# Preparing the weights of a transformer layer on eight cores: direct bf16 slab loads and folds at other places in the order of work

## The edit

The slabs are loaded in bf16 by DMAs that GpSimd issues, each to a place of its own in tiles that set-up does not otherwise use (lnT3, PT, y_sb, q_sb, sq_sb, k_sb, v_sb), the 24 of c_attn_w once part of the feed-forward weights has arrived. The casts are gone. A fold takes two slabs into two PSUM banks, with two pairs of banks in turn, and one copy by ScalarE takes both out. Folds 0 to 7 stand behind the eight F1 pieces, folds 8 to 11 behind every second QK. The output's fold becomes eight pieces (CF) and two pieces for the constant row (CE), which fill the attention of tile 0. The loads of tile rows 4 and 5 no longer wait for the slabs.

```diff
--- before.py
+++ after.py
...
@@ -97,10 +97,11 @@
     if n == 0:
         o += [("T2", 2), ("ap2", 3), ("T2", 3)]
         for m in range(8):
-            o += [("fold", m), ("QK", m)] + ([("R", m - 1)] if m > 0 else [])
+            o += [("QK", m)] + ([("fold", 8 + (m - 1) // 2)] if m % 2 else []) + ([("R", m - 1)] if m > 0 else [])
             o += [("NQ",)] if m == 5 else []
-        o += [("fold", 8), ("R", 7), ("fold", 9), ("NK",), ("fold", 10), ("MB",), ("fold", 11)]
-        o += [("V", j) for j in range(4)] + [("fold", f) for f in range(12, 16)] + [("ceff",)]
+        o += [("V", 0), ("R", 7), ("V", 1), ("NK",), ("V", 2), ("MB",), ("V", 3)]
+        for m, k in enumerate([k for k in o if k[0] == "F1"]):
+            o.insert(o.index(k) + 1, ("fold", m))
     else:
         o += [("V", 0), ("T2", 2), ("ap2", 3), ("T2", 3)]
         o += [("QK", 0), ("QK", 1), ("R", 0), ("QK", 2), ("R", 1), ("QK", 3), ("R", 2), ("QK", 4), ("R", 3),
@@ -125,10 +126,15 @@
 
 
 
-TENSOR = {"F1": 8, "QK": 8, "V": 8, "F2": 8, "CP": 5, "R": 3, "T2": 4, "T3": 4, "NQ": 1, "NK": 1}
+TENSOR = {"F1": 8, "QK": 8, "V": 8, "F2": 8, "CP": 5, "R": 3, "T2": 4, "T3": 4, "NQ": 1, "NK": 1, "CF": 3, "CE": 12}
 VECTOR = {"st1": 6, "st2": 6, "st3": 6, "ap2": 3, "ap3": 3, "F1": 3, "QK": 6, "V": 3, "CP": 3, "F2": 3,
-          "NQ": 3, "NK": 4, "MB": 2}
+          "NQ": 3, "NK": 4, "MB": 2, "CF": 3, "CE": 6}
 PARTS = {"F1": 4, "QK": 4, "V": 4, "F2": 4, "CP": 2}
+
+
+def _project():
+
+    return [("CF", 0, g, h) for g in range(4) for h in range(2)] + [("CE", 0, 0), ("CE", 0, 1)]
 
 
 def _split(o):
@@ -189,6 +195,8 @@
     nt = seq // T
     ns = bpc * nt
     behind = [k for n in (_behind_of(s, nt, ns) if s >= 0 else []) for k in _behind(n)]
+    if s == 0:
+        behind = _project()
     fill = _split(_weave(_ahead(s + 1, ns) if s + 1 < ns else [], behind))
     if not 0 <= s < ns:
         return fill
@@ -326,7 +334,25 @@
     PT4 = PT.ap().rearrange("p (b r t) -> p b r t", b=2, r=4)
     PS3 = PS.ap().rearrange("p (b w) -> p b w", b=8)
     PSB4 = PSB.ap().rearrange("p (b d w) -> p b d w", b=8, d=8)
-    wb = PT
+    cpb = lnT3.bitcast(F32)
+
+    def slab(k):
+
+        if k < 2:
+            return lnT3[:, 1024 * k:1024 * k + 1024]
+        if k < 6:
+            return PT[:, 1024 * (k - 2):1024 * (k - 2) + 1024]
+        if k < 12:
+            return y_sb[:, 1024 * (k - 6):1024 * (k - 6) + 1024]
+        if k < 14:
+            return q_sb[:, 2048 + 1024 * (k - 12):2048 + 1024 * (k - 12) + 1024]
+        if k < 16:
+            return sq_sb[:, 1024 * (k - 14):1024 * (k - 14) + 1024]
+        if k < 24:
+            kv, i = (k_sb, k - 16) if k < 20 else (v_sb, k - 20)
+            return kv[:, 2048 + 1024 * i:2048 + 1024 * i + 1024]
+        kv, i = (k_sb, k - 24) if k < 28 else (v_sb, k - 28)
+        return kv[:, 3 * 2048 + 1024 * i:3 * 2048 + 1024 * i + 1024]
 
     def bank(i, hi=512):
         return PS[:, 512 * i:512 * i + hi]
...
@@ -398,16 +412,6 @@
             t = n % NT
             for dst, src in ((cos_sb, d_cos4), (sin_sb, d_sin4)):
                 sy.dma_start(out=dst[:], in_=src[:, T * t:T * t + T]).then_inc(*K.up("rope_in", n, 16))
-
-        def slab(k):
-            before = slab_use(k)
-            if before is not None:
-                K.wait_ge(sy, "sync", caster(before)[1], ("cast", before))
-            else:
-                K.wait_ge(sy, "sync", "dve_done", ("me", min(7, SLAB[k] - 3)))
-            src = d_wattn[128 * k:128 * k + 128, :] if k < 24 else d_cpT[128 * (k - 24):128 * (k - 24) + 128, :]
-            sy.dma_start(out=x_sb[:, 1024 * SLAB[k]:1024 * SLAB[k] + 1024], in_=src).then_inc(
-                *K.up("xin%d" % SLAB[k], ("slab", k), 16))
 
         sy.dma_start(out=x_sb[:, 11 * 1024:12 * 1024], in_=d_disha2).then_inc(*K.up("disha_in", 0, 16))
         sy.dma_start(out=consts[:], in_=d_consts).then_inc(*K.up("const_in", 0, 16))
@@ -422,15 +426,11 @@
         load_rope(0)
         K.wait_ge(sy, "sync", "dve_done", ("me", 0))
         load_x(3)
-        for k in range(32):
-            slab(k)
-        K.wait_ge(sy, "sync", "dve_done", "smalls")
-        sy.dma_start(out=r_sb[0:1, :], in_=d_cpb[:, 0:512]).then_inc(*K.up("cpb_in", 0, 16))
-        sy.dma_start(out=yraw[0:1, :], in_=d_cpb[:, 512:1024]).then_inc(*K.up("cpb_in", 0, 16))
-        last = {SLAB[k]: k for k in range(32)}
         for i in range(4, min(NXA, NSUB)):
-            K.wait_ge(sy, "sync", caster(last[i])[1], ("cast", last[i]))
+            K.wait_ge(sy, "sync", "dve_done", ("me", i - 3))
             load_x(i)
+        K.wait_ge(sy, "sync", "pe_done", ("fold", 0))
+        sy.dma_start(out=cpb[0:1, 0:1024], in_=d_cpb).then_inc(*K.up("cpb_in", 0, 16))
 
         def keep_x1(i):
             K.wait_ge(sy, "sync", "dve_done", ("ev", "F1", i // 4, i % 4, 1))
@@ -447,7 +447,7 @@
             if i >= NXC:
                 K.wait_ge(sy, "sync", "out%d" % s, i - NXC)
             else:
-                K.wait_ge(sy, "sync", caster(last[s])[1], ("cast", last[s]))
+                K.wait_ge(sy, "sync", "dve_done", ("me", min(7, s - 3)))
             K.wait_ge(sy, "sync", "out%d" % (i % NXA), i)
             sy.dma_start(out=xc(i), in_=x1_d[i]).then_inc(*K.up("xin%d" % s, i, 16))
 
@@ -519,10 +519,21 @@
             pool.tensor_scalar(bexp[:, 4 * (n % 2):4 * (n % 2) + 4], mroot[:], -1.0, None,
                                ALU.mult).then_inc(*K.up("pool_done", ("bexp", n)))
 
+        def load_slab(k):
+            src = d_wattn[128 * k:128 * k + 128, :] if k < 24 else d_cpT[128 * (k - 24):128 * (k - 24) + 128, :]
+            pool.dma_start(out=slab(k), in_=src).then_inc(
+                *K.up("w_in%d" % (k // 2) if k < 24 else "cp_in", ("slab", k // 2), 16))
+
         load_xT(0)
+        K.wait_ge(pool, "pool", "me_in4", 0)
+        for k in range(24):
+            load_slab(k)
         for k in plan:
             if k[0] in ("st1", "st2", "st3"):
                 rstd(*k)
+            elif k == ("fold", 0, 8):
+                for i in range(24, 32):
+                    load_slab(i)
             elif k[0] == "R":
                 square(*k[1:])
             elif k[0] == "MB":
@@ -572,8 +583,7 @@
             for j in range(4):
                 K.wait_ge(pe, "pe", *emptied(("T2", n, j)))
             if n == 0:
-                K.wait_ge(pe, "pe", "act_done", ("fold", 2 * m))
-                K.wait_ge(pe, "pe", "dve_done", ("fold", 2 * m + 1))
+                K.wait_ge(pe, "pe", "act_done", ("fold", m))
             for d in ds:
                 mm = pe.matmul(bank(bk), wqk_w[:, 1024 * d + 128 * m:1024 * d + 128 * m + 128],
                                lnT2_3[:, d, :], start=(d == 0), stop=(d == 7))
...
@@ -667,8 +676,6 @@
                 b = CHUNKS[e - 1]
                 K.wait_ge(pe, "pe", "act_done", ("ln", b[0], b[1] // nchunk(b[0])))
                 K.wait_ge(pe, "pe", "dve_done", ("yraw", b[0], b[1] // nchunk(b[0])))
-            if e == 0:
-                K.wait_ge(pe, "pe", "dve_done", ("y", -1, 3))
             first, last = c == 0, c == nchunk(n) - 1
             for r in range(4):
                 pe.matmul(PS[32 * r:32 * r + 32, 2048 + off:2560],
@@ -682,46 +689,39 @@
 
         def fold(f):
 
+            bk = 2 + 2 * (f % 2)
+            K.wait_ge(pe, "pe", "w_in%d" % f, ("slab", f))
+            if f >= 2:
+                K.wait_ge(pe, "pe", "act_done", ("fold", f - 2))
+            else:
+                K.wait_ge(pe, "pe", "dve_done", "biases")
             for k in (2 * f, 2 * f + 1):
-                K.wait_ge(pe, "pe", caster(k)[1], ("cast", k))
-                if k < 24:
-                    bk = 2 + k % 2
-                    if k >= 2:
-                        K.wait_ge(pe, "pe", caster(k - 1)[1], ("fold", k - 2))
-                    else:
-                        K.wait_ge(pe, "pe", "dve_done", "biases")
-                    for c in range(8):
-                        mm = pe.matmul(PS[:, 512 * bk + 64 * c:512 * bk + 64 * c + 64],
-                                       wb[:, 1024 * (k % 4) + 128 * c:1024 * (k % 4) + 128 * c + 128],
-                                       bd_q if k < 8 else bd_kv, start=True, stop=True)
-                    mm.then_inc(*K.up("pe_done", ("fold", k)))
-                    continue
-                g, o = divmod(k - 24, 2)
-                for h in range(2):
-                    src = wb[:, 1024 * (k % 4) + 512 * h:1024 * (k % 4) + 512 * h + 512]
-                    bk = 2 * (g % 2) + h
-                    if o == 0 and g == 0:
-                        K.wait_ge(pe, "pe", "dve_done", ("me", 7))
-                    elif o == 0 and g == 1:
-                        K.wait_ge(pe, "pe", "dve_done", ("fold", 23))
-                        K.wait_ge(pe, "pe", "act_done", ("fold", 22))
-                    elif o == 0:
-                        K.wait_ge(pe, "pe", "dve_done", ("cpfold", g - 2, h))
-                    pe.matmul(PS[64 * o:64 * o + 64, 512 * bk:512 * bk + 512], bd_l2o, src,
```

(182 more changed lines are left out.)

## The program it belongs to

```python
x = x + 0.5 * ffn(layernorm(x))          # first feed-forward
x = x + attention(layernorm(x))
x = x + 0.5 * ffn(layernorm(x))          # second feed-forward

def ffn(x, weight, disha):               # weight [1024, 1024], disha [64, 1024]
    pooled = x.reshape(*x.shape[:-1], x.shape[-1] // 64, 64).sum(axis=-2)
    return x @ weight.T + pooled @ disha

def attention(x):                        # 16 heads, latent size 32, causal
    q, k, v = split(x @ c_attn_w.T + c_attn_b)
    q_lat, k_lat, v_lat = q @ q2l_w.T + q2l_b, k @ kv2l_w.T + kv2l_b, v @ kv2l_w.T + kv2l_b
    q_lat, k_lat = rope(q_lat), rope(k_lat)
    att = softmax(causal((q_lat @ wqk_w.T + wqk_b) @ k_lat.T / sqrt(32)))
    return heads_joined((att @ v_lat) @ l2o_w.T + l2o_b) @ cproj_w.T + cproj_b
```

## Where the time went without the edit

| | |
|---|---|
| median of 3 runs | 2224.3 us (2221.86 to 2290.79) |
| profiled execution, its own time | 2225.42 us |
| profiled execution, span of the slowest core | 2223.9 us (all cores 2216.3 to 2223.9) |
| busy: TensorE (PE), ScalarE (ACT), VectorE (DVE), GpSimd (POOL) | 80%, 59%, 53%, 15% of the span |
| PE busy, first six of 40 slices of 55.6 us, in tenths | 3 6 7 7 7 8 |
| DMA busy, same slices, in tenths | 8 4 6 5 1 2 |
| GB/s, same slices | 232 133 208 157 53 53 |
| queue of the hardware DMAs | 47956 packets, 160.50 MB, 21.2% of 16 engines |
| queue of GpSimd's DMAs (xT to bf16; bytes as written) | 16896 packets, 16.78 MB, 5.9% of 16 engines |

### One profiled run, no edit

How to read it: one execution, slowest core, us unless ns; L and a number is a source line. 1 busy time by engine, 2 the same in 40 slices (tenths; PEclk the granted TensorE clock), 3 DMA queues, 4 the chain that set the end, 5 groups by cost and what they waited for, 6 DMA issues and landing times.

```text
span 2223.9 us, 36782 instructions; the slowest of 8 cores (2216.3 to 2223.9 us)
## 1 busy us (share of the span) xinstructions
PE 1789.9 (80%) x13578; PEld 607.7 (27%) x13578; DVE 1180.2 (53%) x2038; ACT 1315.6 (59%) x985; POOL 330.2 (15%) x582
## 2 busy tenths in 40 slices
PE   3677788888887888888887788888887778887777
PEld 0222222223232222323222232222222222222222
DVE  5556555645545555545546655655555655543334
ACT  1233576766664565766664466676774455676772
POOL 1112121111112111111111221111111211010000
PEclk9788999999999999999999999999999989998999
DMA  8465121214123132314214132412414021111211
GB/s 232 133 208 157 53 53 55 60 66 130 39 81 86 62 78 89 77 53 105 77 57 110 53 77 74 103 53 77 105 43 124 34 76 53 48 39 39 76 36 60
DMA packets 65025, 179.62 MB, mean 81 GB/s; under 512 B 5970, under 2 KB 26706, under 8 KB 64852
## 3 DMA queue, kind: packets, MB, share of 16 engines
q1 hardware_dynamic: 47956, 160.50, 21.2%
q0 software_dynamic: 16896, 16.78, 5.9%
HBM read 126.92 MB, written 67.11 MB: 87 GB/s over the span
## 4 chain that ended last, share of the span: by engine, by line
PE 54%; ACT 18%; DVE 15%; issue 10%; DMA 1%; POOL 1%; DVEq 0%; SPq 0%; ACTq 0%; POOLq 0%
ACT PT L1039 16%; PE PS L578 9%; PE PS L631 8%; PE PS L648 7%; PE PS L555 7%; PE PS L674 6%; PE PS L622 4%; DVE bn L815 4%; PE PS L611 4%; PE PS L679 3%; DVE PT L918 2%; DVE ln_sb L833 2%; PE PS L567 1%; DVE w_sb L871 1%; PE PS L620 1%
## 5 line engine op out<-in xcount | busy, mean ns | idle before, releaser
L1039 ACT ACTIVATE PT<-PS,bexp 128x2048 bf16<-128x2048 f32 (+3 forms) x640 | 1094.0, 1709 | 592.9 <-PE PS L648 592.5
L648 PE MATMUL PS<-q_sb,k_sb 32*128 32x512 bf16 (+3 forms) x2560 | 237.8, 359 | 147.6 <-ACT PT L1039 146.0
L578 PE MATMUL PS<-lnT,wqk_w 128*128 128x512 bf16 x1024 | 288.1, 411 | 56.9 <-DVE w_sb L871 19.7
L674 PE MATMUL PS<-PT,v_sb 128*32 128x512 bf16 (+3 forms) x2560 | 241.3, 366 | 79.8 <-DVE PT L918 72.3
L555 PE MATMUL PS<-me_w,xT_sb 128*128 128x512 bf16 x1024 | 272.3, 394 | 23.4 <-DVE x_sb L842 15.5
L631 PE MATMUL PS<-me_w,lnT 128*128 128x512 bf16 x1024 | 269.4, 384 | 16.3 <-DVE x_sb L858 8.7
L815 DVE BATCH_NORM_STATS2 bn<-x_sb 128x6 f32<-128x512 f32 x384 | 244.5, 678 | 2.1
L679 PE MATMUL PS<-PT,consts_sb 128*32 128x512 bf16 (+3 forms) x2560 | 235.7, 357 | 0.0
L871 DVE SCALAR_TENSOR_TENSOR u_sb<-PS,bqk,cos_sb 128x512 bf16<-128x512 f32 x128 | 95.9, 749 | 254.6 <-PE PS L578 253.9
L858 DVE SCALAR_TENSOR_TENSOR x_sb<-PS,x_sb 128x512 f32<-128x512 f32 x128 | 88.4, 691 | 203.9 <-PE PS L631 191.8
L497 POOL TENSOR_SCALAR vv<-mv 128x1 f32<-128x1 f32 x192 | 40.6, 212 | 993.4 <-DVE mv L818 992.5
(11 more groups left out here) (87 smaller groups left out, 1551.7 us busy)
## 6 DMA issues: line engine op xcount, KB each, us to landing
x_sb<-x SPq DMA_DIRECT2D x64, 512.0 KB, 5.3
x_d<-x_sb SPq DMA_DIRECT2D x64, 512.0 KB, 2.9
x_sb<-x_d SPq DMA_DIRECT2D x64, 512.0 KB, 3.6
out<-x_sb SPq DMA_DIRECT2D x64, 512.0 KB, 2.7
xT_sb<-xT POOLq DMA_DIRECT2D x32, 512.0 KB, 10.5
x_sb<-w_attn SPq DMA_DIRECT2D x24, 512.0 KB, 6.0
x_sb<-ffnT SPq DMA_DIRECT2D x8, 512.0 KB, 17.3
x_sb<-cprojT SPq DMA_DIRECT2D x8, 512.0 KB, 7.1
```

The source lines that it names most:

```text
L578: mm = pe.matmul(bank(bk), wqk_w[:, 1024 * d + 128 * m:1024 * d + 128 * m + 128], lnT2_3[:, d, :], start=(d == 0), stop=(d == 7))
L648: mm = pe.matmul(PS[:, 512 * r + off:512 * r + 512], k_sb[32 * r:32 * r + 32, 2048 * kt + T * g + 128 * (c % 4): 2048 * kt + T * g + 128 * ...
L674: pe.matmul(PS[32 * r:32 * r + 32, 2048 + off:2560], v_sb[:, 2048 * kt + 512 * (c % 4) + 128 * g + 32 * r: 2048 * kt + 512 * (c % 4) + 128 ...
L1039: act.activation(PT4[:, e % 2, :, off:], PS3[:, 0:4, off:], AF.Exp, bias=bexp[:, b:b + 1]).then_inc(*K.up("act_done", ("exp", n, i)))
```

## Measured

The kernel now needs 1.4% less time.

The changed kernel takes 2192.2 us (median of 4 runs), 2224.4 us before: a ratio of 0.9855, with a 95% interval of 0.9838 to 0.9873. That is 1.45% faster, some 32 us. The lowest runs are 2189.1 and 2221.9 us.

What follows compares the result with a forecast made beforehand. Set-up was taken as bound by projections waiting for folds, with no engine full. About 29 us saved there, less feed-forward and first-attention losses, was put at 18 to 22 us off 2224: 2204 us, range 2184 to 2222.

Steps and rivals of the forecast that it cites:

- 29 us taken from the stage: Between first projection and first scores: the forecast saving, from 82.4 us down to some 53.
- the 6 us of fold matmuls: First feed-forward: the eight folds beside it cost TensorE 128 matmuls, 6 us.
- Set-up is bound by waits for folds through VectorE's cast and copy: Set-up: no engine full; projections wait for folds through VectorE's cast (1.51 us with its waits) and copy (0.61), 17.6 us altogether.
- The stage from the first projection to the first scores falls from 82 to about 53 us: Set-up before the first scores: 82.4 us shrink to some 53 of projections, rotations, hand-overs, last folds and maxima.
- the eight projections, 23.8 us: Set-up: the q and k projections keep TensorE busy 23.8 us, counted unchanged after the change.
- The rotations: Set-up: two operations of 0.75 us per q or k projection, 12 us, alternating with projections because a bank must be emptied.
- Folds 8 to 11 and the maxima: Set-up before the first scores: these folds and the maxima together take about 4 us.
- The four v projections: Set-up before the first scores: the four projections of v take about 10 us.
- The feed-forward loses 5 to 8 us to folds and late slabs: First feed-forward: later folds wait a little for slabs needing 54 us at 232 GB/s; 5 to 8 us lost.
- The output's fold slows the first attention by about 5 us: Attention of tile 0: the output's fold, with 5.2 us of VectorE copies and the constant row, adds about 5 us.
- The way to the other side, GpSimd's queue or slabs at half rate: First feed-forward: a full queue or half-rate slabs would stall it 40 to 50 us, giving about 2245 us.

## Afterwards

### Why the prediction was right, and which terms were off

The time that was forecast, 2204 us with 2184 to 2222, and the direction held: 2192.2 us were measured. The mechanism held too, but several terms of the sum were mis-sized, and the gain was 32 us where 18 to 22 were forecast. Nor do those 18 to 22 follow from their terms: 29 us taken from the stage, less 5 for the first attention and 5 to 8 for the feed-forward, leave 16 to 19 us (10 to 13 if the 6 us of fold matmuls come on top of the 5 to 8). That the time still fell well inside the range owes something to its width and to errors of opposite sign: the stage shrank by 13.5 us more than forecast, and the first attention grew by 5 us more.

The main cause of the outcome is that the 24 casts of the c_attn_w slabs left VectorE and ScalarE. Before, each q or k projection waited for a chain through rotation, cast, fold copy. With the bf16 loads alone, and every fold in its old place, the kernel took 2198.9 us, 0.9891 of before (0.9863 to 0.9920), and the first scores came 19.5 us earlier (142.4 instead of 161.9). With 24 casts of the same form put back into such a kernel (its loads bf16, each fold copied out in two halves, by ScalarE and VectorE, with the casts and without), the first scores came at 158.2 against 143.9 without them, and the time was 2213.6 us against 2200.0 and 2200.9. The rest, 8 us (2198.9 to 2190.7), came with the folds' new places.

Point by point:

- *Set-up is bound by waits for folds through VectorE's cast and copy.* Right. The cast on that chain took up to 1.51 us. A projection started 6.87 us behind the last where that cast was longest, and 6.6 in the mean; with the casts gone and the folds still between the projections it is 4.16 and 4.9, in the changed kernel 3.54 and 3.6 (core 5). In one of the seven gaps of before the chain ran through ScalarE's cast (1.05) instead.
- *The stage from the first projection to the first scores falls from 82 to about 53 us.* Right in direction, too small: it fell to 39.5. The term that was furthest off is the one for the eight projections, 23.8 us, which was taken over at the durations of before. The same 64 matmuls took 16.3 us on core 5, since the granted clock of the stretch was 0.94 and more instead of 0.76. The lower clock goes with the casts: with them put back into a kernel that loads bf16 it was 0.75 to 0.82 on all eight cores from 80 to 112 us, and without them 0.86 to 1.00. How they bring it about is not shown, and it is not all: cores 0 and 1 of the changed kernel were granted only 0.78 in that execution, and there the stage took 43 to 44 us. The rotations were put at 12 us, two operations for each of eight projections; only six pairs stand on the chain, 8.5 us, as the first two projections run back to back and the last rotation has the last fold beside it. Folds 8 to 11 and the maxima were put at 4 us and take about 3: three of these folds run inside the rotations' waits, and the last one shows (0.48 of matmuls, 1.03 of copy). The four v projections held to their 10 us within 1.
- *The feed-forward loses 5 to 8 us to folds and late slabs.* Wrong in its effect. Late slabs held TensorE for 2.1 to 7.7 us, depending on the core, yet the first projection starts 2.4 us earlier (79.6 to 77.2): before, it had to wait there for the casts, matmuls and copies of the first fold (3.8 us from the last transpose to the first projection on core 5), which are now done (1.3 us).
- *Places of the folds.* With the q, k and v folds beside the feed-forward the first scores come 10 us earlier than with the folds between the projections (132.3 against 142.4, the output's fold ahead in both), and 15 us earlier with the output's fold inside the attention (116.5 against 131.3). In time it is 5 us in the first pair (2194.2 against 2198.9) and 12.5 in the second (2190.7 against 2203.2), where the interval of each ratio is 5 to 6 us to either side. Part of the difference between the pairs is a wait: with the output's fold ahead and the others beside the feed-forward seven cores wait 2.3 to 5.1 us for the output's slabs, and with all folds in their old places none does.
- *The output's fold slows the first attention by about 5 us.* Too small: by 10.4 against before (88.0 to 98.4), and by 13 against the same kernel with that fold ahead (85.3 to 98.4). It has 40 matmuls and 14 operations of VectorE, 9.7 us of work on TensorE and 9 us on VectorE, in a stretch where TensorE is busy 76% of the time and VectorE 65% (core 5). The granted clock was lower there as well, 0.88 against 0.92 before. Its move out of set-up is thus given back nearly whole: with the fold put ahead of the attention again the first scores came 16 us later, the attention was 13 us shorter, and the kernel took 2194.2 us beside 2190.7, with intervals that overlap.
- *The way to the other side, GpSimd's queue or slabs at half rate.* It did not come. GpSimd issued the 24 loads in 12.9 us (24.6 to 37.6) and its first scale factor was ready at 46.7, ahead of its use at 50.7.

One part is open: the first attention takes 85 us, not 88, in every variant whose output's fold stands ahead of it. Some of that may be the constant row, which now ends in two pieces and frees VectorE sooner; no run takes it alone.

### What to carry to other kernels

A load that converts on the way takes a cast off the engines. Here that was worth much because the cast stood between two matmuls of a chain; VectorE's busy share over the whole program, 53% before and after, does not show it. When waits in front of TensorE go, look for the clock as well: the matmuls of that stretch may get shorter, so durations of before may overstate what is left. Work moved out of a stage full of waits into one that is itself two thirds full or more can be mostly given back, here 13 of 16 us; check both stages.

### What the runs showed of the hardware

**A VectorE cast takes up to 2.2 times as long when GpSimd's instruction starts first.** In the kernel before, the same instruction takes from 0.68 to 1.51 us. Timeline of core 5, 76 to 160 us, engine POOL, then engine DVE (of its rows only casts of L937):

```profile
95.77 1.04 POOL L510 TENSOR_TENSOR sq_sb<-q_sb 128x512 bf16<-128x512 bf16 x1 [5.87 <-ACT q_sb L1055]
102.64 1.04 POOL L510 TENSOR_TENSOR sq_sb<-q_sb 128x512 bf16<-128x512 bf16 x1 [5.83 <-ACT q_sb L1055]
110.32 1.23 POOL L510 TENSOR_TENSOR sq_sb<-q_sb 128x512 bf16<-128x512 bf16 x1 [6.65 <-ACT q_sb L1055]
116.16 1.04 POOL L510 TENSOR_TENSOR sq_sb<-k_sb 128x512 bf16<-128x512 bf16 x1 [4.61 <-PE PS L595]
```

```profile
95.84 1.51 DVE L937 CAST PT<-x_sb 128x1024 bf16<-128x1024 f32 x1
102.71 1.51 DVE L937 CAST PT<-x_sb 128x1024 bf16<-128x1024 f32 x1
109.98 0.68 DVE L937 CAST PT<-x_sb 128x1024 bf16<-128x1024 f32 x1
116.73 1.02 DVE L937 CAST PT<-x_sb 128x1024 bf16<-128x1024 f32 x1
...
150.15 0.68 DVE L937 CAST PT<-x_sb 128x1024 bf16<-128x1024 f32 x1
```

The cast takes 1.51 us where GpSimd's square starts 0.07 us ahead of it, 1.02 where it starts 0.57 ahead, and 0.68 where GpSimd is idle; the square keeps its 1.04. Where the cast starts first (109.98) it keeps its 0.68, and the square takes 1.23. All seven casts that start inside a square end 0.54 to 0.55 us behind it. So up to 0.83 us of a period of 6.87 came from the meeting of two instructions; on the chain of the eight projections it is 3.6 us in five meetings, an estimate from these durations less 0.68 each. The Trainium skill, "SBUF — State Buffer", section "Who interferes with whom", describes a port pair that VectorE in a 2-port mode and GpSimd take in turn, exclusively, whoever starts first holding it for its whole instruction; the trace agrees in that the one that starts later is the one held up: the square starts first, ends at 96.81, and the cast ends 0.54 us behind that, at 97.35.

**A DMA that casts nearly keeps the rate of its source bytes.** The changed kernel's DMAs on core 1, 20 to 122 us:

```profile
DMA packets 9548, 21.75 MB, mean 213 GB/s; under 512 B 986, under 2 KB 2613, under 8 KB 9541
...
q0 software_dynamic: 5768, 9.53, 61.5%
q1 hardware_dynamic: 3773, 12.13, 37.5%
```

The queue of the casting loads wrote 9.53 MB in 61.5% of 102 us, so 152 GB/s as written and 304 GB/s as read in f32 (both worked out from the row); the other queue moved 12.13 MB in 37.5%, 317 GB/s. The GB/s line looks a third lower there (213) than at 20 to 30 us (329) while the engines are full in both, because bytes are counted as written. The Trainium skill, "DMA: Bandwidth & Descriptors", section "SWDGE vs HWDGE vs iDMA", says that only GpSimd's DMAs can cast; no run here shows another engine trying.

**The granted clock differs between cores that do the same work.** In one execution of the changed kernel cores 0 and 1 were granted 0.78 and 0.77 from 76 to 122 us and the other six 0.93 to 0.95; in another execution, profiled later, no core stood out and all eight had their first scores within 113.4 to 118.4 us. No run here tells what decides it.
